# DLRM tower on one core: high parts through PSUM, split ids transfers, reordered turns, last ReLUs on VectorE

**Profiler page.** How to read it: one execution, slowest core, us unless ns; L and a number is a source line. 1 busy time by engine, 2 the same in 40 slices (tenths; PEclk the granted TensorE clock), 3 DMA queues, 4 the chain that set the end, 5 groups by cost and what they waited for, 6 DMA issues and landing times.

```text
span 404.6 us, 8290 instructions
## 1 busy us (share of the span) xinstructions
PE 364.9 (90%) x2993; PEld 350.4 (87%) x2993; DVE 235.4 (58%) x248; ACT 137.2 (34%) x337; POOL 288.2 (71%) x316
## 2 busy tenths in 40 slices
PE   2748589899999999999999999999999999999956
PEld 1748588899898999999899989999899989999845
DVE  5998157935579353945578364945587455921301
ACT  5533232323333233423333332434233433323311
POOL 5887777777777777777777777777777777776320
PEclk9986989999999999999999999999999999999979
DMA  7993222532244421532144322432144223322120
GB/s 213 261 244 101 69 67 72 147 91 73 54 120 100 98 54 52 154 96 74 54 121 105 92 54 77 136 96 70 53 125 121 72 54 99 98 69 61 38 52 1
DMA packets 35544, 38.32 MB, mean 95 GB/s; under 512 B 19454, under 2 KB 28533, under 8 KB 35530
## 3 DMA queue, kind: packets, MB, share of 16 engines
q0 software_dynamic: 9632, 19.29, 18.1%
q1 hardware_dynamic: 16787, 14.45, 13.4%
q10 hardware_dynamic: 9111, 4.39, 4.9%
HBM read 32.51 MB, written 5.58 MB: 94 GB/s over the span
## 4 chain that ended last, share of the span: by engine, by line
PE 67%; POOL 19%; issue 7%; DMA 4%; ACT 1%; ACTq 1%; DVE 0%; POOLq 0%; SPq 0%
POOL gathered L366 19%; PE ps_g L435 18%; PE ps_s L405 13%; PE ps_s L407 13%; PE ps_m L447 8%; PE ps_t L417 6%; PE ps_m L455 5%; DMA gathered<-tbl_dram,ids_now 3%; PE ps_s L497 1%; PE ps_m L463 1%; ACT feats L563 1%; ACTq L275 1%; DMA ids_all<-ids_gathered_dram 1%; DMA z_last<-z 1%; PE ps_g L484 1%
## 5 line engine op out<-in xcount | busy, mean ns | idle before, releaser
L366 POOL DMA_INDIRECT gathered<-tbl_dram,ids_now x252 | 237.8, 944 | 76.8 <-issue 75.0
L685 DVE TENSOR_TENSOR one_hot<-ids_rep,ps_r 125x1280 fp32r<-125x1280 int16 (+1 forms) x144 | 179.4, 1302 | 8.8 <-PE ps_s L407 5.8
L405 PE MATMUL ps_s<-one_hot,table_hi 125*128 125x256 f32 x624 | 156.3, 291 | 5.0 <-DVE table_lo L750 4.2
L407 PE MATMUL ps_s<-one_hot,table_lo 125*128 125x256 f32 x624 | 151.8, 283 | 0.0
L405 PEld LDWEIGHTS ps_s<-one_hot,table_hi 125*128 125x128 f32 x624 | 120.4, 193 | 5.6 <-issue 4.5
L407 PEld LDWEIGHTS ps_s<-one_hot,table_lo 125*128 125x128 f32 x624 | 120.6, 193 | 0.0
L558 DVE COPY z<-ps_g 104x416 f32<-104x416 f32 x64 | 37.7, 590 | 123.7 <-PE ps_g L435 123.6
L435 PE MATMUL ps_g<-feats 128*104 128x104 f32 x1024 | 101.1, 258 | 2.7 <-ACT feats L563 1.8
L435 PEld LDWEIGHTS ps_g<-feats 128*104 128x104 f32 x1024 | 98.7, 174 | 5.6 <-issue 2.8
L563 ACT ACTIVATE feats<-ps_s 128x256 f32<-128x256 f32 x72 | 27.7, 384 | 106.5 <-PE ps_s L407 106.5
L417 PE MATMUL ps_t<-ident,gathered 128*128 128x128 f32 x288 | 46.2, 279 | 19.4 <-DMA gathered<-tbl_dram,ids_all 11.9
(11 more groups left out here) (46 smaller groups left out, 81.1 us busy)
## 6 DMA issues: line engine op xcount, KB each, us to landing
z_dram<-z SPq DMA_DIRECT2D x28, 169.0 KB
ids_rep<-ids ACTq DMA_DIRECT2D x21, 192.0 KB, 4.6
gathered<-tbl_dram,ids_now POOLq DMA_INDIRECT x252, 2.5
table_raw<-tbl_dram SPq DMA_DIRECT2D x6, 448.0 KB
table_raw<-tbl_dram SPq DMA_DIRECT2D x3, 560.0 KB
packed<-z_dram SPq DMA_DIRECT2D x56, 29.2 KB
packed<-z_dram SPq DMA_DIRECT2D x28, 22.8 KB
gathered<-tbl_dram,ids_all POOLq DMA_INDIRECT x36, 7.3
```

What stands on the lines that cost most here:

```text
L366: pool.indirect_dma_start(gathered[:, j, s, :], None, tables[GATHERED[s]], bass.IndirectOffsetOnAxis(ids[:, s:s + 1], 0),).then_inc(rows_g ...
L405: pe.matmul(ps_s[:, i % 2, 0:CHUNK], table_hi[:, rows, :], picks, start=(first + b == 0), stop=False)
L407: mm = pe.matmul(ps_s[:, i % 2, 0:CHUNK], table_lo[:, rows, :], picks, start=False, stop=(first + b == BLOCKS[i] - 1))
L685: dve.tensor_tensor(one_hot[:, at % SET_RING, 0:n * CHUNK].rearrange("p (b s) -> p b s", b=n), ids_rep[0:RP, i, :].unsqueeze(1).broadcast_ ...
```

**Old kernel.**

- median of 3 runs: 409.51 us (408.02 to 410.27)
- profiled execution: 406.54 us, span 404.6 us
- PE busy: 364.9 us, 90%
- GpSimd (POOL) busy: 288.2 us, 71%
- VectorE (DVE) busy: 235.4 us, 58%
- ScalarE (ACT) busy: 137.2 us, 34%
- mean granted TensorE clock: 0.975 of full

**Task.**

```python
e = jnp.stack([tbl_0[ids[:, 0]], ..., tbl_26[ids[:, 26]]], axis=1)      # (2048, 27, 128)
z = jnp.einsum('bfd,bgd->bfg', e, e)[:, TRIL_I, TRIL_J]                 # 351 pairs
h = jnp.concatenate([z, dense_ctx], axis=1)                             # (2048, 367)
h = jnp.maximum(h @ W_top1 + b_top1, 0.0)                               # 512
h = jnp.maximum(h @ W_top2 + b_top2, 0.0)                               # 256
y = h @ W_top3                                                          # (2048, 1)
```

**Change tried.** Four parts. (1) ScalarE copies each table's high part once more, in pieces of four blocks, into a ring of four PSUM banks (`copy_hi`), and the subtraction that makes `table_lo` reads it from there, piece by piece. (2) The ids of the first chunk's gathers come in a transfer of their own, and the first selected ids and the other ids go through ScalarE's queue; ScalarE makes a copy of one element first, and stores the narrowed ids after the first high part. (3) In TensorE's steps the turns of tile 1 and the halves of the layers change places, with products between them, and the one-hot matrices of the next chunk are made after other products. (4) The first ReLU of the last tiles goes to VectorE (tile 0), and to ScalarE and VectorE by turns (tile 1).

```diff
--- before.py
+++ after.py
@@ -49,6 +49,11 @@
 IDS_PIECE = 3
 RAW_AHEAD = 4
 
+LO_BLOCKS = 4
+LO_PIECES = [(i, b, min(LO_BLOCKS, n - b)) for i, n in enumerate(BLOCKS) for b in range(0, n, LO_BLOCKS)]
+LO_RING = 4
+LO_AHEAD = 2
+
 RP_PARTS = [(0, 112), (112, RP)]
 
 
@@ -92,6 +97,10 @@
     return sum(t <= i for t, _, _ in SETS)
 
 
+def lo_through(i):
+    return sum(t <= i for t, _, _ in LO_PIECES)
+
+
 PRODUCTS = [("product", n) for n in range(BANKS)]
 
 STEPS_0 = [("select", 0), ("select", 1), ("turn0", 0), ("select", 2), ("turn0", 1), ("select", 3), ("turn0", 2),
@@ -102,8 +111,9 @@
 SELECTS = [("select", 0), ("select", 1), ("turn0", 0), ("select", 2), ("turn0", 1), ("select", 3), ("turn0", 2),
            ("select", 4), ("turn0", 3), ("select", 5), ("turn0", 4), ("select", 6), ("select", 7), ("select", 8)]
 
-STEPS = SELECTS + [("turn1", 0)] + PRODUCTS[0:4] + [("layer1", 0)] + PRODUCTS[4:6] + [
-         ("turn1", 1), ("layer1", 1)] + PRODUCTS[6:8] + [("turn1", 2), ("layer2", 0), ("turn1", 3), ("turn1", 4),
+
+STEPS = SELECTS + [("turn1", 0), ("layer1", 0)] + PRODUCTS[0:4] + [("turn1", 1), ("layer1", 1)] + PRODUCTS[4:6] + [
+         ("turn1", 2), ("layer2", 0), ("turn1", 3), ("layer2", 1), ("turn1", 4)] + PRODUCTS[6:8] + [
          ("layer3", 0)] + PRODUCTS[8:]
 
 STEPS_LAST = STEPS + [("last1", 0), ("last2", 0), ("last3", 0), ("last1", 1), ("last2", 1), ("last3", 1)]
@@ -125,7 +135,7 @@
 
 LAST_BY_POOL = [[0, 4, 2], [0, 0, 4]]
 
-ONE_HOT_AFTER = {1: [0], 3: [1], 5: [2], 7: [3, 4, 5]}
+ONE_HOT_AFTER = {0: [0, 1, 2], 3: [3, 4], 5: [5]}
 assert sum(ONE_HOT_AFTER.values(), []) == list(range(AHEAD))
 
 
@@ -198,6 +208,9 @@
                                                            ps_t[:].rearrange("p n s -> p (n s)")]
         assert 2 * CHUNK == 512 and 2 * len(ps_ids) >= N_SELECTED
 
+        ps_hi = ps_ids[:LO_RING]
+        assert LO_BLOCKS * DIM <= 512
+
         ps_last1 = [[ps_t[:, n, :] for n in range(N1)],
                     [ps_g[:, n, 0:TILE] for n in range(G_RING)] + [ps_m[:, 0, 0:TILE]]]
         ps_last2 = [[ps_s[:, j, n * TILE:(n + 1) * TILE] for n in range(N2)] for j in range(TILES)]
@@ -205,6 +218,7 @@
         ids16 = nc.dram_tensor("ids16", (N_SELECTED, BATCH), I16, kind="Internal").ap()
         assert all(ROWS[f] < 2 ** 15 for f in SELECTED)
 
+        ids_begun = sem("ids_begun")
         ids_loaded = sem("ids_loaded")
         ids_staged = sem("ids_staged")
         gathers_begun = sem("gathers_begun")
@@ -221,6 +235,7 @@
         raw_loaded = [sem(f"raw_loaded{i}") for i in range(N_SELECTED)]
         weights_loaded = sem("weights_loaded")
         hi_made = sem("hi_made")
+        hi_copied = sem("hi_copied")
         lo_made = sem("lo_made")
         row_ids_made = sem("row_ids_made")
         row_ids_placed = sem("row_ids_placed")
@@ -242,6 +257,7 @@
         last_by_pool = [[sem(f"last_by_pool{j}_{c}") for c in range(KC)] for j in range(TILES)]
         l1_made = sem("l1_made")
         h1_made = sem("h1_made")
+        last_h1_by_dve = sem("last_h1_by_dve")
         l2_made = sem("l2_made")
         h2_made = sem("h2_made")
         l3_made = sem("l3_made")
@@ -303,8 +319,7 @@
                     for s in range(QUAD):
                         load_spans(sp, packed, 0, z_dram, c, s, packed_ready)
 
-            sp.dma_start(ids_all[:], ids_gathered).then_inc(ids_loaded, 16)
-            sp.dma_start(ids_first[:], ids_selected[:, 0:CHUNK]).then_inc(ids_first_loaded, 16)
+            sp.dma_start(ids_all[:, 0:TILES * NG], ids_gathered[:, 0:TILES * NG]).then_inc(ids_begun, 16)
             for i, f in enumerate(SELECTED):
                 for p0, p1 in RP_PARTS:
                     sp.dma_start(raw_table(i)[p0:p1, :], tables[f].rearrange("(p b) d -> p (b d)", p=RP)[p0:p1, :]
@@ -356,7 +371,7 @@
                     for i, (first, n) in enumerate(TURNS):
 
                         if is_first(k):
-                            pool.wait_ge(ids_loaded, 16)
+                            pool.wait_ge(ids_begun, 16)
                             ids = ids_all[:, j * NG:(j + 1) * NG]
                         else:
                             pool.wait_ge(ids_staged, TILES * NT * (k - 1) + NT * j + i + 1)
@@ -395,7 +410,7 @@
                 elif i >= 2:
                     pe.wait_ge(selected_copied, N_SELECTED * k + i - 1)
                 if is_first(k):
-                    pe.wait_ge(lo_made, i + 1)
+                    pe.wait_ge(lo_made, lo_through(i))
                 for at, (table, first, n) in enumerate(SETS):
                     if table != i:
                         continue
@@ -448,13 +463,14 @@
                                        packed[0:KROWS[c], c, :], start=(c == 0), stop=(c == KC - 1))
                 mm.then_inc(l1_made, 1)
 
-            def layer2(m):
-                pe.wait_ge(h1_made, N1 * (m + 1))
-                for n in range(N2):
-                    for c in range(N1):
-                        mm = pe.matmul(ps_m[:, n, :], w2_sb[:, c, n * P:(n + 1) * P], h1[:, c, :],
-                                       start=(c == 0), stop=(c == N1 - 1))
-                mm.then_inc(l2_made, 1)
+            def layer2(m, n):
+                if n == 0:
+                    pe.wait_ge(h1_made, N1 * (m + 1))
+                for c in range(N1):
+                    mm = pe.matmul(ps_m[:, n, :], w2_sb[:, c, n * P:(n + 1) * P], h1[:, c, :],
+                                   start=(c == 0), stop=(c == N1 - 1))
+                if n == N2 - 1:
+                    mm.then_inc(l2_made, 1)
 
             def layer3(m):
                 pe.wait_ge(h2_made, N2 * (m + 1))
@@ -484,7 +500,7 @@
                     mm = pe.matmul(ps_last1[j][n], w1_sb[0:KROWS[c], c, n * P:(n + 1) * P],
                                    packed_last[0:KROWS[c], c, j * TILE:(j + 1) * TILE],
                                    start=(c == 0), stop=(c == KC - 1))
-                    if c == KC - 1 and (j == 1 or n == N1 - 1):
+                    if c == KC - 1:
                         mm.then_inc(l1_made, 1)
 
             def last2(j):
@@ -492,8 +508,12 @@
                     pe.wait_ge(y_made, 1 + CHUNKS - 1)
                 for n in range(N2):
                     for c in range(N1):
-                        if n == 0:
-                            pe.wait_ge(h1_made, N1 * (CHUNKS - 1 + j) + c + 1)
+                        if n == 0 and j == 0:
+                            pe.wait_ge(last_h1_by_dve, c + 1)
+                        elif n == 0 and c % 2 == 0:
+                            pe.wait_ge(h1_made, N1 * (CHUNKS - 1) + c // 2 + 1)
+                        elif n == 0:
+                            pe.wait_ge(last_h1_by_dve, N1 + c // 2 + 1)
                         mm = pe.matmul(ps_last2[j][n], w2_sb[:, c, n * P:(n + 1) * P],
                                        h1[:, c, j * TILE:(j + 1) * TILE], start=(c == 0), stop=(c == N1 - 1))
                 mm.then_inc(l2_made, 1)
@@ -519,7 +539,7 @@
                     if kind == "layer1":
                         layer1(k - 1, i)
                     if kind == "layer2":
-                        layer2(k - 1)
+                        layer2(k - 1, i)
                     if kind == "layer3":
                         layer3(k - 1)
                     if kind == "last1":
@@ -568,6 +588,16 @@
                 copy(table_hi[:, BLOCK_AT[i]:BLOCK_AT[i] + BLOCKS[i], :].rearrange("p b d -> p (b d)"),
                      raw_table(i)).then_inc(hi_made, 1)
 
+            def copy_hi(i):
+
+                act.wait_ge(hi_made, i + 1)
+                for at, (table, first, n) in enumerate(LO_PIECES):
+                    if table == i:
+                        at_least(act, lo_made, at - LO_RING + 1)
+                        rows = slice(BLOCK_AT[i] + first, BLOCK_AT[i] + first + n)
+                        copy(ps_hi[at % LO_RING][0:RP, 0:n * DIM],
+                             table_hi[:, rows, :].rearrange("p b d -> p (b d)").bitcast(F32)).then_inc(hi_copied, 1)
+
             def copy_selected(k, i):
                 if i == 0:
                     at_least(act, products_made, BANKS * k)
@@ -622,11 +652,11 @@
                 for s in range(QUAD):
                     load_spans(act, packed_last, TILE, z_last[1], 1, s, last_ready[1][1])
 
-            def last_relu1(j):
-
-                for n in range(N1):
-                    act.wait_ge(l1_made, 2 * (CHUNKS - 1) + (1 if j == 0 else n + 2))
-                    act.activation(h1[:, n, j * TILE:(j + 1) * TILE], ps_last1[j][n], ACT.Relu,
+            def last_relu1():
+
+                for n in range(0, N1, 2):
+                    act.wait_ge(l1_made, 2 * (CHUNKS - 1) + N1 + n + 1)
+                    act.activation(h1[:, n, TILE:2 * TILE], ps_last1[1][n], ACT.Relu,
                                    bias=b1_sb[:, n:n + 1]).then_inc(h1_made, 1)
 
             def turn_of_loop(k, more):
@@ -635,6 +665,8 @@
                         copy_selected(k, i)
```

(45 more changed lines are left out.)

**Estimate beforehand.** The prediction took GpSimd's gathers as the bound where the change acts first. It summed -7.5 (gathers), +1.5 (products) and -1 (slack) to -7, plus -0.5 for the tail: 402.0 us, range 398.5 to 407.0.

**Outcome.** Faster: a run takes 2.4% less time than it did.

| | before | after |
|---|---|---|
| median | 409.47 us (408.02 to 410.27) | 399.62 us (398.46 to 399.98) |
| profiled execution, its span | 406.54 us, 404.6 us | 399.49 us, 397.4 us |

The ratio of after to before is 0.9758, with a 95% interval of 0.9724 to 0.9792: 2.4% faster. The profiled execution of before was quicker than its median, so the spans differ by 7.2 us and the medians (of four runs each) by 9.9 us. The traces account for the 7.2 us.

The account below looks back on a forecast made before the run.

Parts of the forecast that it names:

- The main cause: First chunk: nine table_lo subtractions with two SBUF operands stretch GpSimd's gathers; high part in PSUM brings gathers 7.0 us earlier.
- The smaller first ids transfer: Start of the gathers: the first ids transfer, which took 2.71 us, gets smaller and brings about 0.5 us more.
- The path from the gathers to the last turn: End of the gathers: last turns stand close behind last gathers; PE has about 2 us of slack, 1 us counted as gain.
- two products moved behind the last turn: After the last turn on PE: two products now stand behind it and add 1.5 us.
- the shorter work per chunk: Around each chunk's last turn: new order removes most 0.6 to 0.8 us waits, about 0.8 us a chunk; PE keeps up.
- The tail: Last tiles: VectorE takes away PE's 5.0 us wait for tile 0's ReLU, tile 1's loads then bind; counted as -0.5 us.
- half the clock: Tile 1's first layer, about 394.5 instead of 396.4 us: an idle PE runs it at half clock, eating most of 2 us.
- The way to the other side: First chunk: ScalarE's 18 extra copies hold up subtractions, PE falls 8 us behind for good, about 412 us; slower had chance 0.05.

**Why the prediction was right, and where its steps missed.**

**The main cause.** The kernel got faster because VectorE's nine subtractions no longer hold up GpSimd's gathers. The first 36 gathers took 7.1 us more than 0.945 us each before, and 0.3 us more after. Putting the first part alone (the copies to PSUM, and the subtraction in pieces that reads them) into the old kernel gave 400.2 us against 408.8 us; taking the first part alone out of the new kernel gave 405.6 us (7.0 us lost by the gathers again), where with it the kernel takes 399.6 us. The prediction named this mechanism and counted 7.0 us. It holds in both directions. The first part works in two ways: the pieces alone, with both operands still in SBUF, took the old kernel to 405.0 us (from 408.6 us on that chip) and left the gathers 3.75 us too long; the new kernel with only the high part read from SBUF again took 403.0 us, 2.8 us of it lost by the gathers. The prediction had not named the pieces as a cause.

The Trainium skill, page "SBUF — State Buffer", section "Who interferes with whom", says that a VectorE instruction with two SBUF inputs contends with a GpSimd instruction that reads SBUF. The runs here agree: beside a subtraction with one input in PSUM a gather took 0.94 to 0.95 us, beside one with both in SBUF up to 1.91 us.

**Why an early delay reached the end.** The gathers run almost without a break, 1.25 us apart, over all eight chunks. Whatever delays one of the first 36 delays the last by nearly as much: 37th gather 7.8 us earlier, last gather 7.1 us earlier, where the prediction had 7.5 us. The smaller first ids transfer was counted at 0.5 us; the first gather came 0.89 us earlier. But the last gathers did not hold TensorE in the old kernel. It waited for a gather for the last time at 126.05 us, and from there went on at its own pace, 44.72 us a chunk. So the delay reached the end through TensorE's waits in the first three chunks. With the first part alone and the old order, the last wait for a gather was at 51.33 us, and the last turn came 6.1 us earlier than before.

**The path from the gathers to the last turn was wrong and its term too small, and this is the step that failed.** The prediction said that the last turns stand close behind the last gathers, took the last gather to start near 371.1 us, gave TensorE about 2 us of slack, and counted 1 us of it as a gain on top of the gathers' 7.5 us. The last gather started at 369.88 us and the turn at 376.59 us, 6.71 us later; in the new kernel the two are 2.63 us apart, so that the term was 4.1 us and not 1 us. The sum up to the last product is -7.1 -4.1 +1.5 (two products moved behind the last turn) = -9.7 us, and the last copy of z did start 9.7 us earlier, at 374.08 us instead of 383.77 us. The forecast was -7.

Where do the 4.1 us arise? At the fourth turn of tile 0 in the seventh chunk the new kernel is 7.1 us ahead (297.84 us, after its last full wait for a gather, and 304.98 us before). From there to the last turn TensorE takes 67.6 us, and took 71.6 us before: that is the 4.1 us, and it comes from the order of the steps, not from the gathers. With the old order in the new kernel the last turn came at 369.50 us, 4.1 us later than with the new one, though its last gather started 0.7 us earlier. Of these 4.1 us 1.5 us are the two products that no longer stand ahead of the turn, and the rest, 2.6 us, is gained: the last copy of z started at 376.69 us with the old order. The prediction had the shorter work per chunk (0.8 us; measured 44.72 us without waits for gathers before, and 45.07 us with 1.22 us of such a wait after, so about 0.9 us), but used it only to let TensorE keep up.

**The tail had the wrong sign.** The prediction counted -0.5 us: tile 0's ReLU off ScalarE's queue, then a wait for tile 1's data and half the clock. The ReLU wait did go, from 5.01 to 0.53 us. But the tail grew by 2.5 us (20.8 to 23.3 us), because the new order puts tile 0's last two product banks behind the last turn. Tile 0's copies of z then end at 367.9 us, only 6.8 us ahead of tile 1's (12.3 us before: 372.1 and 384.4 us), and SyncE issues loads for tile 0 until 378.7 us. Tile 1's store stands behind them in SyncE's list, and starts at 378.80 us. Giving the last chunk its old order made the tail 3.0 us shorter and the kernel 1.7 us faster by the spans (395.7 us against 397.4 us). The prediction had looked at the products moved behind the turn only as 1.5 us of work, not as the time at which tile 0's transfers begin.

**Half clock.** The granted clock was 0.60 of full in 380 to 390 us, after TensorE came out of the 4.28 us wait for tile 0's data: first layer of tile 0 in 5.49 us (2.86 us in the old kernel), second in 3.75 us. With the old order in the last chunk the same two took 2.86 and 2.06 us, and the slow stretch (0.66 of full in 380 to 390 us) came after the 3.5 us wait for tile 1's data instead. That part of the forecast was right in kind, for another tile. The clock alone does not explain the longer tail. Tile 1's first layer began 15.2 us after the start of the last copy of z, at 389.27 us, and 10.0 us after it with the old order in the last chunk. SyncE issued its loads for that layer until 387.27 us, and in the run with the old order in the last chunk the layer began 1.5 us after the last such issue; by that measure the data came near 388.8 us, an estimate, and a full clock would have saved about 0.5 of the 5.2 us. About 2 us of them came back, since tile 1's layers then ran at full clock.

**The way to the other side did not come.** The prediction feared that ScalarE's copies would make VectorE's subtractions late. It counted 18 copies of about 0.55 us; there were 21, most of 0.59 us. They held VectorE up once in the first chunk, by 0.56 us:

```profile
30.60 1.62 DVE L803 TENSOR_TENSOR table_lo<-table_raw,ps_g 125x512 fp32r<-125x512 f32 x3 [0.56 <-ACT ps_g L583]
```

**The total.** The two misses, -2.7 us up to the last product and +3.0 us behind it against the forecast, nearly cancel in the span: -7.2 us, where -7.5 us had been forecast. That they did was luck. The median fell by 9.9 us and not by 7.2 us, mostly because the profiled execution of before was 3 us quicker than the median; the forecast subtracted from the median what it had read from that execution. So 402.0 us came within 2.4 us of the measured 399.6 us, with errors that partly offset.

What stays open: with the old order of steps, the ids transfers and the last ReLUs together brought 1.3 us by the spans (398.6 us with the first part alone, 397.3 us with both of them added), and the new order of steps nothing in the total (397.4 us). The ids transfers and the ReLUs were not undone one by one.

**What to carry to other kernels.**

When one engine issues work almost without a break from start to end, look for its longer-than-usual instructions in the first microseconds, and for what runs on the other engines at their start; a few held-up instructions there can be paid almost in full at the end (here 7 us of gathers, 6 us of time). When the order of steps changes, ask for each moved step not only what it costs on its own engine but which transfers wait for it: here 1.5 us of products moved by one place cost 3.0 us of tail. And do not take the engine that binds at the start to bind at the end: look for the last row in which one engine waits for the other (here 126.05 us of 404.6 us), and read the distance of the two from their own rows there.

**What the runs showed of the hardware.**

- A subtraction of VectorE with both operands in SBUF holds up a gather that starts while it runs: the gather ends about 0.82 us after the subtraction (subtraction 12.63 to 13.85 us, gather 12.82 to 14.67 us). A gather that began 0.34 us ahead of such a subtraction was not held up (0.94 us), nor was the subtraction (1.50 us, and 1.49 us for two others of its size; the new kernel without the first part).
- The hold grows with the length of one instruction: with one subtraction of 1.22 to 1.49 us per table the first 36 gathers lost 7.1 us, with the same work in pieces of about 0.69 us and less they lost 3.75 us.
- The comparisons that make the one-hot matrices (1.2 to 1.4 us each, one operand in PSUM, one in SBUF) hold up no gather. Nor do the pieces with the high part in PSUM. The place of the operand did not change VectorE's own time: two pieces took 1.28 us from PSUM and 1.29 us from SBUF.
